# Skip-term sums of a gated convolution from two half-precision parts instead of one single-precision matmul

### Which function is being tuned?

```
kv = vr[:, :, :, None, :] * x2r[:, :, None, :, :]          # 8 x 8 products of rows, D = 1024 long
y  = irfft(rfft(kv, n=2L) * k_f)[..., :L]                  # causal convolution with the filter k
y  = y + kv * skip                                         # the skip term
out = einsum('bhijl,bhil->bhjl', y, x1r)                   # sum over i; here x1r = x2r = the context
```

### What does the change do?

The products are split into a half-precision high part, made by a new ScalarE copy (`skip_high`), and a half-precision low part, made by a new GpSimd subtraction (`skip_low`), which lands in the first half of the products' own buffer. The high part lies in a slice of `w_lo`, a buffer that the convolution fills only at its end. TensorE sums the two parts with a half-precision matrix of ones over `U_S` (1/16, exact), four matmuls of 512 columns, and the scaling of `skw` by 1/`U_S` at the start goes.

```diff
+        group16 = sb("c_group16", [P, P], F16)
+        wv_hi = w_lo[:, W_ORDER[-1], :]
+        wv_lo = wv[:, :].bitcast(F16)[:, 0:D]
...
         @block.gpsimd
             pool.wait_ge(const_in, 48)
-            nc.gpsimd.tensor_scalar(skw[:, :], skw[:, :], 1.0 / U_S, None, ALU.mult).then_inc(skw_done, 1)
+            nc.gpsimd.tensor_scalar(group16[:, :], group[:, :], 1.0 / U_S, None, ALU.mult).then_inc(group_done, 1)
             nc.gpsimd.memset(mhalf[:, :], -0.5).then_inc(skw_done, 1)
-            pool.wait_ge(skw_done, 2)
+            pool.wait_ge(skw_done, 1)
...
+            def skip_low(h):
+                pool.wait_ge(wv_hi_done, h + 1)
+                nc.gpsimd.tensor_tensor(wv_lo, wv[:, :], wv_hi, ALU.subtract).then_inc(wv_lo_done, 1)
...
             norm_scale(0)
             skip_products(0, 0)
+            skip_low(0)
...
                 add_skip(h, r)
                 sum_blocks(h, q, 0)
+                if has_next:
+                    skip_low(h + 1)
                 sum_blocks(h, q, 1)
...
         @block.tensor
-            pe.wait_ge(const_in, 48)
+            pe.wait_ge(group_done, 1)
...
             def skip_sums(h, results):
-                pe.wait_ge(p_made, h + 1)
+                pe.wait_ge(wv_lo_done, h + 1)
                 wait(pe, res_done, results)
                 for n in range(2):
-                    m = nc.tensor.matmul(bankT[:, n, :], group[:, :], wv[:, n * 512:(n + 1) * 512], start=True, stop=True)
+                    cols = slice(n * 512, (n + 1) * 512)
+                    nc.tensor.matmul(bankT[:, n, :], group16[:, :], wv_hi[:, cols], start=True, stop=False)
+                    m = nc.tensor.matmul(bankT[:, n, :], group16[:, :], wv_lo[:, cols], start=False, stop=True)
                 m.then_inc(sk_filled, 1)
...
         @block.scalar
+            def skip_high(h):
+                act.wait_ge(p_made, h + 1)
+                wait(act, sk_filled, h)
+                nc.scalar.activation(wv_hi, wv[:, :], ACT.Copy).then_inc(wv_hi_done, 1)
...
-            act.wait_ge(skw_done, 2)
+            act.wait_ge(const_in, 48)
...
             weigh(0)
+            skip_high(0)
...
                 high(h, q, "7")
+                if has_next:
+                    skip_high(h + 1)
                 seed(h, 0, 0)
                 seed(h, 0, 1)
```

More of the change, by code:

```diff
@@ L1013, in conv_phase @@
         p_made = sem("c_p_made")
+        wv_hi_done = sem("c_wv_hi_done")
+        wv_lo_done = sem("c_wv_lo_done")
+        group_done = sem("c_group_done")
         v_filled = sem("c_v_filled")
```

### Where does the old version spend its time?

The page is one execution under the profiler, slowest core; times in us unless marked ns, Lnnn a source line. Parts: engine busy times, 40 slices in busy tenths (PEclk is TensorE's granted clock), DMA queues, the critical chain, the costliest instruction groups (busy, mean ns, idle before and its releaser), DMA issues. The chain is left out here.

```text
span 6548.9 us, 98931 instructions
## 1 busy us (share of the span) xinstructions
PE 6339.6 (97%) x33540; PEld 2802.4 (43%) x33540; DVE 5277.7 (81%) x6977; ACT 3000.0 (46%) x3886; POOL 3531.2 (54%) x1963
## 2 busy tenths in 40 slices
PE   6999999999999999999799999999999999999899
PEld 3433344433344443334344444444444444444344
DVE  6667776666776666776799999999999999999787
ACT  3454544445454445554444544544444445444111
POOL 2455544455554445554467667667666676676000
PEclk9999999999999999999899999999999999999999
DMA  4232223322222232222222222222222222221677
GB/s 129 69 68 55 60 68 71 74 66 64 50 70 71 69 73 66 62 45 69 72 94 87 78 94 82 83 91 82 86 91 74 93 91 74 94 85 67 164 183 174
DMA packets 700828, 546.24 MB, mean 83 GB/s; under 512 B 499248, under 2 KB 600112, under 8 KB 700272
## 3 DMA queue, kind: packets, MB, share of 16 engines
q1 hardware_dynamic: 700272, 539.25, 30.7%
HBM read 323.13 MB, written 165.12 MB: 75 GB/s over the span
## 5 line engine op out<-in xcount | busy, mean ns | idle before, releaser
L1157 POOL TENSOR_TENSOR c_z<-c_z 128x1024 f32<-128x1024 f32 (+1 forms) x512 | 1096.3, 2141 | 846.1 <-DVE c_z L1432 825.8
L802 DVE TENSOR_REDUCE a_max<-a_ps 128x1 f32<-128x512 f32 x2048 | 1320.2, 684 | 154.9 <-PE a_ps L492 151.9
L452 POOL TENSOR_TENSOR a_base<-a_base,a_probs 128x1024 f32<-128x1024 f32 x448 | 1061.4, 2399 | 612.3 <-PE a_ps L580 518.2
L1220 PE MATMUL c_y<-c_u_hi,c_toe 128*128 128x512 f16 x3584 | 1359.6, 379 | 7.8 <-DVE c_z L1432 4.7
L1221 PE MATMUL c_y<-c_u_lo,c_toe 128*128 128x512 f16 x3584 | 1359.2, 379 | 0.0
L1222 PE MATMUL c_y<-c_u_hi,c_toe 128*128 128x512 f16 x3584 | 1359.1, 379 | 0.0
L723 ACT ACTIVATE a_probs<-a_score 128x1024 f32<-128x1024 f32 x768 | 772.8, 1024 | 531.0 <-PE a_score L568 475.9
L1432 DVE TENSOR_TENSOR c_z<-c_y,c_cT 128x512 f32<-128x512 f32 x1024 | 679.5, 682 | 179.9 <-PE c_y L1222 174.7
L1311 ACT ACTIVATE c_u_hi<-c_u 128x1024 f16<-128x1024 f32 x512 | 539.9, 1055 | 600.7 <-DVE c_u L1406 591.2
L1424 DVE TENSOR_TENSOR c_u_lo<-c_u,c_u_hi 128x1024 f16<-128x1024 f32 x512 | 760.0, 1494 | 3.0 <-ACT c_u_hi L1311 3.0
L492 PE MATMUL a_ps<-a_ks,a_qs 96*128 96x512 f16 x2048 | 747.8, 383 | 4.8 <-DVE a_max L802 2.5
(11 more groups left out here) (162 smaller groups left out, 9618.9 us busy)
## 6 DMA issues: line engine op xcount, KB each, us to landing
filter_rows<-filter_halves SPq DMA_DIRECT2D x64, 960.0 KB, 7.0
a_xin<-in_x SPq DMA_DIRECT2D x64, 512.0 KB, 4.5
a_xres<-in_x SPq DMA_DIRECT2D x32, 1024.0 KB, 6.3
a_qs<-a_qk_hi SPq DMA_DIRECT2D x512, 64.0 KB, 2.0
x_rows<-a_xres SPq DMA_DIRECT2D x32, 1024.0 KB, 4.6
c_xr<-x_rows SPq DMA_DIRECT2D x64, 512.0 KB, 6.8
c_cT<-in_ctx_T SPq DMA_DIRECT2D x64, 512.0 KB, 3.7
c_cr<-in_ctx SPq DMA_DIRECT2D x64, 512.0 KB, 5.2
```

The costliest lines, as they stand in the source:

```text
L452: nc.gpsimd.tensor_tensor(base[:, g % 2, heads, :], base[:, g % 2, heads, :], block_of(g, t)[:, heads, :], ALU.add).then_inc(added, 1)
L802: nc.vector.reduce_max(maxima[:, g % 2, chunk, c:c + 1], bank[:, :], AX_X).then_inc(freed, 1)
L1157: nc.gpsimd.tensor_tensor(zz[:, :, 0:width], zz[:, :, 0:width], zz[:, :, width:2 * width], ALU.add).then_inc(tree_step, 1)
L1220: nc.tensor.matmul(out[:, :], w_hi, hi[:, cols], start=first, stop=False, skip_group_check=True)
```

### How long did it take before?

| | |
|---|---|
| median of 3 runs | 6548.73 us |
| the profiled execution's own time | 6550.7 us |
| its span | 6548.9 us |
| TensorE busy | 6339.6 us (97%) |
| VectorE busy | 5277.7 us (81%) |
| ScalarE busy | 3000.0 us (46%) |
| GpSimd busy | 3531.2 us (54%) |
| granted TensorE clock, mean | 0.994 |

### What was expected?

TensorE was taken to bound the convolution, so a channel costs the sum of its matmuls. 6548.7 us less 54 for shorter skip sums plus 3 at the start gave about 6498 us, range 6490 to 6520.

### Did it help?

New time over old: 0.9942, so faster.

The changed kernel took 6510.74 us, the median of 4 runs (6509.45 to 6513.47), beside 6548.58 us for the kernel before (6546.74 to 6550.03): 37.8 us less, a ratio of 0.9942 with a 95% interval of 0.993 to 0.9955. That is inside the forecast range of 6490 to 6520, but 13 us above the forecast time, and only about 70% of the 54 us that the shorter matmuls were to bring.

What follows compares the result with a forecast made beforehand.

Steps and rivals of the forecast that it cites:

- its one gain: Convolution's steady loop: four half-precision matmuls take 0.86 us instead of 1.72, saving 0.86 us in each of 63 channels, 54 us.
- the sum: Convolution channel: if GpSimd's subtraction slows VectorE's SBUF-to-SBUF subtraction once, VectorE rises to 43.7 of 44.1 us, still under TensorE.
- The adverse case named beforehand: VectorE, delayed twice or more, frees banks late; TensorE waits over 1.1 us a channel, about 6565 us; slower by over 0.2%: 0.03.
- The longer first chain: Start of the convolution: product, high part, low part delay the first channel once, by 2 to 3 us.

### Why was the prediction right in direction and range, and 13 us off in time?

**The main cause of the result.** The kernel became faster because in the convolution TensorE sets the pace and its sums of the skip term shrank from 1.72 to 0.87 us in each of 63 channels. The prediction took this as its one gain, 0.86 us a channel or 54 us. With the two half-precision parts' matmuls and the ScalarE copy kept, and only GpSimd's new subtraction left out (the high part summed twice in place of high and low), the kernel took 6501.0 us beside 6550.4 for the kernel before, and a steady channel went from 44.96 to 44.11 us on average. This step was right in mechanism and size.

**The shortfall.** The changed kernel took 6510.7 us beside 6548.6, where 6498 was forecast. The missing part is GpSimd's subtraction colliding with VectorE. VectorE makes the low part of the next channel's products by a subtraction with both operands in SBUF, and GpSimd's new subtraction falls beside the first of them. In 51 of 63 channels the new subtraction does not hold it up, and it takes 1.21 to 1.65 us (what is above 1.2 is the rest of the GpSimd instruction ahead of the new one). In 12 channels GpSimd starts first, in most by less than 0.15 us; there VectorE's instruction takes 2.88 to 3.17 us, and from one product of VectorE with the skip sum to the next it takes 45.25 to 45.45 us instead of 44.0. Between 3950 and 5950 us 9 such channels lie, and TensorE has exactly 9 waits for VectorE there (all its waits in this stretch: us in total, times, longest; "issue" is for nothing that the profile shows, at turns of the loop):

```profile
PE c_y L1235 <- DVE c_z L1455: 5.6, 9, 0.7
PE c_y L1235 <- issue: 0.7, 3, 0.2
```

Counted between the starts of its matmuls, TensorE lost 0.63 to 0.82 us at each of the twelve, 9.4 us in all. Over the loop the mean channel is 44.24 us with the subtraction and 44.06 without: 11 us. The first two channels hold 2.5 us of it, without a lost start: there TensorE did not yet set the pace. (These two are a little more than 11 us together, as the stops at the turns of the loop differ between the two traces.)

**The step that failed.** The forecast of 6498 us had no term for TensorE waiting, and that is the step that was short. The prediction saw that the subtraction would make VectorE wait once a channel, and judged it by the sum: 43.7 us of work in 44.1 us, tight, but under TensorE. The sum was about right (42.6 of 44.0 us in an ordinary channel, 43.7 of 45.3 in a slow one) and was the wrong test. VectorE meets TensorE once early in each channel, where it idles, and then has to free a bank some 20 us later; what counts is the lateness gathered between those two points, and only about 1.1 us of it is free. Without the subtraction, from the early wait to the end of VectorE's second SBUF-to-SBUF subtraction behind it took 8.45 us, and up to 9.6 us cost TensorE nothing. An ordinary channel of the changed kernel spends that room almost to the end (0.8 us on the second subtraction, up to 0.4 on the first), and a lost start, 1.7 to 2.0 us on the first, goes over it by 0.6 to 0.8. That VectorE had idle time did not help: with the old single-precision sums and the new copy and subtraction added, VectorE idled more than 2 us a channel and the kernel still took 6575.7 us, 25 us more than before. With VectorE held until GpSimd's subtraction was done it took 6595.6 us, 45 us more than before. The adverse case named beforehand, missed deadlines for freeing banks, is thus what happened, in 12 channels of 63 and for up to 0.8 us each, instead of for over 1.1 us in all.

**What was luck.** The measured time lies inside the forecast range, but the range had no working for a lost start. With every start lost, at 0.8 us each, the loss would be about 50 us and the gain gone (an estimate from the twelve). That it was twelve hung on leads that were mostly under 0.15 us, and nothing in the prediction secured it.

**It is the lateness, not the lost start as such.** With GpSimd's subtraction held back until VectorE's first low part was done, no start was lost, and the kernel took 6507.6 us beside 6550.4, a difference from the changed kernel that the noise covers. An ordinary channel now had VectorE 0.2 us over the room (9.8 us from the early wait to the end of the second subtraction) and took 44.20 us. My expectation of 6495 us for it fell by the same mistake: it looked at one instruction and not at the sum of delays up to the deadline.

**The start.** The longer first chain (product, high part, low part) was priced at 2 to 3 us. From the first instruction of the stage on ScalarE to VectorE's first product with the skip sum (`weigh_skip`) it took 37.75 us instead of 36.51: 1.2 us, once.

**The sum after the fact.** From the first to the last of these products of VectorE it took 2827.4 us before and 2776.0 without the subtraction: 51.4 us gained in the loop. Less 11.3 us for the subtraction and 1.2 us at the start, 38.9 us are left, and the traced spans differ by 39.0 us. That this fits to 0.1 us is in part luck: the stage before the convolution took 2.0 us longer in the trace of the kernel after, and the time behind the loop 2.1 us less. The gain is 51 and not 54 us mostly because in the first two channels, while the stage fills, TensorE was not the bound (42.34 us before and 42.87 after with the subtraction left out; 42.92 and 43.15).

### What carries over to other kernels?

Before giving work to GpSimd beside a nearly full VectorE, look at which VectorE instructions have both operands in SBUF during that time: each can be held for the rest of GpSimd's instruction, as here, and which of the two waits may hang on a few hundredths of a microsecond. Do not judge such a delay by the engine's idle time per period: find the last point at which it waited for the pacing engine, and the next result that the pacing engine needs from it, and compare the sum of delays between the two with the room there. A histogram of period lengths (50 at 44.0, 12 at 45.3 to 45.4) shows an intermittent loss that the mean hides; make the same histogram of the kernel before, whose 11 distances of 45.0 to 45.5 us have another cause, the turn of the loop.

### What was not expected of the hardware?

Which of the two engines loses is decided by hundredths of a microsecond, and the loser waits for all that is left of the other's instruction. VectorE's 1.22 us instruction took 3.17 us when it started 0.03 us behind GpSimd's 2.13 us instruction, and GpSimd's took 3.11 us when it started 0.14 us behind; VectorE's next instruction, with one operand in PSUM, took 1.21 us while GpSimd's was still running. A loop of fixed order could so alternate between two channel lengths on VectorE 1.3 us apart (0.8 us in TensorE's step), at irregular distances of 2 to 7 channels, with the granted clock at 1.00 (2.4 GHz) in both kinds.
